# Two owner loads per pair inside the products, a last group placed in two rounds, tile sums spread out: layer 1's expert blocks on one Trainium2 core

## The chip, the cores and the metric

One core of a Trainium2 chip. The metric is the device time of one execution in microseconds (us): for the kernel before, the median of three runs is 1576.02 us (1575.77 to 1577.85). Engines: PE (TensorE; PEld its weight loads), DVE (VectorE), ACT (ScalarE), POOL (GpSimd), SP (SyncE, which here only issues DMAs). Each works through its own list of instructions in order and meets the others at semaphores.

## The reference, cut to what matters

Two decoder layers over 16 x 128 rows of 256 numbers: each an attention, a cross attention and a mixture of experts, each behind a layer norm and added to `x`. The change touches the last of the six parts only, layer 1's experts:

```python
scores = softmax(x @ classifier_weight.T)                 # 40 experts, 32 real and 8 "zero"
_, topk_idx = top_k(scores + e_score_correction_bias, 6)
topk_w = take_along_axis(scores, topk_idx) * 2.5
out0 = x * (weight of the chosen zero experts)
for each of the 32 real experts:
    gate, up = split(x @ Wgu.T, 2)                        # 128 + 128 columns
    out = out + we[:, None] * (silu(gate) * up @ Wd.T)
x = x + out
```

## The kernel before

All activations `xs` (16 tiles T of 128 rows x 256) stay on the chip. Layer 1's experts are two blocks of code, each closed by a barrier of all engines.

**`dispatch`** (L1784) takes the tiles in four groups of four. For a group, DVE normalizes, PE makes the logits, DVE picks six experts a row (`picks`, L1875), PE counts with matmuls how many earlier rows chose the same expert (L2026 to L2032), DVE works out the row of the buffer `sent` for each choice (`places`, L1905), and POOL scatters the rows there with 24 indirect DMAs (L1862), one a tile and choice. `sent` consists of blocks of 128 rows that belong to one expert each; `settle` (L1944) keeps the counts and the list of owners, and then the shares `pw`. Between them DVE makes the low halves of the weights (`low_weights`, L1939).

**`silu_blocks`** (L2038) takes the 128 blocks in 64 pairs m. All four compute engines have fixed lists in which a pair is a step. PE's step (L2244 to L2251) is: `turn(m+3)` transposes a pair's rows; `first(m+2)` makes 12 products with the gate and up weights; `second(m)` makes 6 products with the down weights; `turn_h(m+1)` transposes the hidden rows. Weights stand as high and low bf16 parts, so each product is made of three. Which expert's weights a block uses is read at run time: `owner(b)` (L2189) is a `value_load` of one number into a register of PE's queue, from which the addresses of the weights are computed. In a step two are loaded: one between the halves of `first` (L2211), one behind it (L2214). `second(m)` waits for `lo`, the low part of the hidden rows (`low_h`, L2117), and ACT copies its result out (`out_rows`, L2165) before it goes on to `silu` (L2155) and `high_h` (L2161) of later pairs.

SP stores each pair to `back` (L2089). POOL gathers the results of a group's tiles (L2103), six indirect DMAs a tile, once as many pairs are stored (`done`, L2046) as the group's rows can reach: 28, 40, 52 and 64. DVE adds them into `xs` (`combined`, L2121), three a pair, from six pairs behind `done` on; what is left comes behind the loop. A block of its own then stores `xs` in four DMAs (L2399 to L2405).

Of the kernel before, what the change touches and what calls it, by code (L numbers as in the profile page):

```python
# [5 lines left out]
P = 128  # L6
# [1767 lines left out]
def dispatch_buffers(ctx, nc, sent):  # L1774

    def sb(n, s, d=F32):
        return ctx.enter_context(nc.sbuf_tensor(f"m1_{n}", s, d))

    s = named_semaphores(ctx, nc, "m1", "w_hi w_lo w_in0 w_in1 w_in2 scattered0 scattered1 scattered2 scattered3")
    return dict(s=s, place=sb("place", [P, NT, 8], mybir.dt.int32), pw=sb("pw", [P, NT, TOP1]), owner=sb("owner", [1, NB1], mybir.dt.int32),  # L1780
                wh=sb("wh", [P, NR1, 3 * C], BF16), wl=sb("wl", [P, NR1, 3 * C], BF16),
                sent=sent, back=nc.dram_tensor("back1", (NB1 * P, C), F32, kind="Internal").ap())


def dispatch(nc, K, xs, R, M, w_dram):
# [5 lines left out]
    ROWS = NB1 * P  # L1791
    AHEAD = 3
    with ExitStack() as ctx:
# [39 lines left out]
        scattered = [M["s"][f"scattered{g}"] for g in range(NG)]  # L1833
        block = ctx.enter_context(nc.Block())

        def over_tiles(ap):
            return ap.unsqueeze(1).to_broadcast([P, TG, NR])
# [11 lines left out]
        @block.gpsimd  # L1849
        def _(pool):  # L1850
            pool.iota(index_i[:], pattern=[[1, NR]], base=0, channel_multiplier=0).then_inc(S["iotas"], 1)
            pool.iota(block_i[:], pattern=[[0, 1]], base=0, channel_multiplier=1).then_inc(S["iotas"], 1)
            pool.iota(steps_i[:], pattern=[[P, NT]], base=0, channel_multiplier=0).then_inc(S["iotas"], 1)
            norm_pool(pool, S, Bs[0], K, 0)
            pool.wait_ge(K["s"]["cleared"], 16 * 2 * NG)
            for g in range(NG):
                if g + 1 < NG:
                    norm_pool(pool, S, Bs[(g + 1) % 2], K, g + 1)
                pool.wait_ge(S["placed"], g + 1)
                for t in range(TG):  # L1860
                    for c in range(TOP):
                        pool.indirect_dma_start(  # L1862
                            out=M["sent"], out_offset=bass.IndirectOffsetOnAxis(ap=M["place"][:, g * TG + t, c:c + 1], axis=0),
                            in_=Bs[g % 2]["xn"][:, t, :], in_offset=None, bounds_check=ROWS - 1,
                            oob_is_err=False).then_inc(scattered[g], 16)
            for g in range(NG):
                pool.wait_ge(scattered[g], 16 * TG * TOP)

        @block.vector
        def _(dve):  # L1870
# [34 lines left out]
            def places(g):  # L1905
                dve.wait_ge(S["counted"], g + 1)
                dve.tensor_scalar(cap[:], nb[:], float(P), None, ALU.mult)
                dve.tensor_tensor(cnt2[:], cnt[:], tot[:], ALU.add)
                link(dve.tensor_tensor(r[:], rank[:], over_tiles(cnt[:]), ALU.add))
                dve.tensor_tensor(lt[:], r[:], over_tiles(cap[:]), ALU.is_lt)  # L1910
                link(dve.tensor_tensor(more[:], cnt2[:].unsqueeze(2).to_broadcast([P, NR, NT]),
                                       steps[:].unsqueeze(1).to_broadcast([P, NR, NT]), ALU.is_gt))
                link(dve.tensor_reduce(nb2[:], more[:], AX.X, ALU.add))
                link(dve.tensor_tensor(new[:], nb2[:], nb[:], ALU.subtract))
                src, dst, other = new, e0, e1
                w = 1
                while w < NR:
                    dve.tensor_copy(dst[:, 0:w], src[:, 0:w])
                    link(dve.tensor_tensor(dst[:, w:], src[:, w:], src[:, 0:NR - w], ALU.add))
                    src, dst, other = dst, other, dst  # L1920
                    w *= 2
                incl = src
                link(dve.tensor_scalar(end[:], incl[:], sofar[:], None, ALU.add))
                link(dve.tensor_tensor(base[:], end[:], new[:], ALU.subtract))
                dve.tensor_tensor(off[:], base[:], nb[:], ALU.subtract)
                link(dve.scalar_tensor_tensor(out=d[:], in0=last[:], scalar=1.0, in1=base[:], op0=ALU.add, op1=ALU.subtract))
                link(dve.tensor_tensor(k1[:], lt[:], over_tiles(d[:]), ALU.mult))
                link(dve.tensor_tensor(k2[:], k1[:], over_tiles(off[:]), ALU.add))
                link(dve.scalar_tensor_tensor(out=k3[:], in0=k2[:], scalar=float(P), in1=r[:], op0=ALU.mult, op1=ALU.add))
                link(dve.scalar_tensor_tensor(out=k1[:], in0=k3[:], scalar=1.0, in1=sel[:], op0=ALU.add, op1=ALU.mult))  # L1930
                link(dve.tensor_scalar(key[:], k1[:], -1.0, None, ALU.add))
                for t in range(TG):
                    op = dve.max(p8[:, t, :], key[:, t, :])
                link(op)
                link(dve.tensor_scalar(miss[:], p8[:], 0.0, float(ROWS + 1), ALU.is_lt, ALU.mult))
                link(dve.tensor_tensor(far8[:], p8[:], miss[:], ALU.add))
                dve.tensor_copy(M["place"][:, g * TG:(g + 1) * TG, :], far8[:]).then_inc(S["placed"], 1)

            def low_weights(es):  # L1939
                for e in es:  # L1940
                    dve.wait_ge(M["s"]["w_hi"], e + 1)
                    dve.tensor_tensor(M["wl"][:, e, :], stage[:, e % 3, :], M["wh"][:, e, :], ALU.subtract).then_inc(M["s"]["w_lo"], 1)

            def settle(g):  # L1944
# [12 lines left out]
                if g == NG - 1:  # L1957
                    op.then_inc(S["own_ready"], 1)
                else:
                    link(op)  # L1960
                link(dve.tensor_tensor(eq[:], key[:].unsqueeze(2).to_broadcast([P, TG, TOP, NR]),
# [7 lines left out]
                link(op)  # L1969

# [10 lines left out]
            for g in range(NG):  # L1981
                picks(g)
                if g:
                    low_weights(split_of(g)[:AHEAD])
                places(g)
                settle(g)
                low_weights(split_of(g)[AHEAD if g else 0:])
# [17 lines left out]
        def _(pe):  # L2005
            pe.wait_ge(K["s"]["weights"], 16 * K["n_weights"])
            for g in range(NG):
# [16 lines left out]
                if g >= 1:  # L2024
                    pe.wait_ge(S["placed"], g)
                for t in range(TG):  # L2026
                    for b in range(t):
                        pe.matmul(rank[:, t, :], K["all1"][:], sel[:, b, :], start=(b == 0), stop=False)
                    pe.matmul(rank[:, t, :], K["earlier"][:], sel[:, t, :], start=(t == 0), stop=True)
                for t in range(TG):  # L2030
                    op = pe.matmul(tot[:], K["all1"][:], sel[:, t, :], start=(t == 0), stop=(t == TG - 1))
                op.then_inc(S["counted"], 1)  # L2032
# [4 lines left out]
def silu_blocks(nc, K, xs, M):  # L2037
# [6 lines left out]
    done = [((TOP1 * GT * (g + 1) - NR1) // P + NR1 + 1) // 2 for g in range(NG)]  # L2044
    with ExitStack() as ctx:  # L2045
# [31 lines left out]
        def _(sp):  # L2077
# [5 lines left out]
            for m in range(NP + NX):  # L2083
# [3 lines left out]
                if m >= NX:  # L2087
                    sp.wait_ge(S["y_out"], m - NX + 1 + 2)
                    sp.dma_start(two(M["back"][2 * (m - NX) * P:2 * (m - NX + 1) * P, :]), yr[:, m % NY]).then_inc(stored[m % NY], 16)  # L2089

        @block.gpsimd
        def _(pool):
            pool.memset(got[:], 0.0).then_inc(S["cleared"], 1)
            pool.wait_ge(S["cleared"], 1)
            for T in range(NT):
                g, t = T // TG, T % TG
                if t == 0:
                    for b in range(NY):
                        pool.wait_ge(stored[b], 16 * ((done[g] - b + NY - 1) // NY))
                if g >= 1:  # L2100
                    pool.wait_ge(S["summed"], (T - TG + 1) * TOP1)
                for c in range(TOP1):
                    pool.indirect_dma_start(out=got[:, t, c, :], out_offset=None, in_=M["back"][0:2 * done[g] * P, :],  # L2103
                                            in_offset=bass.IndirectOffsetOnAxis(ap=M["place"][:, T, c:c + 1], axis=0),
                                            bounds_check=2 * done[g] * P - 1, oob_is_err=False).then_inc(arrived[t], 16)

        @block.vector
        def _(dve):
# [27 lines left out]
            for m in range(NP):  # L2136
# [5 lines left out]
                ready = sum(m >= d + 6 for d in done) * TG * TOP1  # L2142
# [40 lines left out]
        def _(pe):  # L2183
# [17 lines left out]
            def first(m):  # L2201
                pe.wait_ge(S["xlo"], m + 3)
                pe.wait_ge(S["prod"], m + 1)
                for a in range(2):
# [6 lines left out]
                    if a == 0:  # L2211
                        owner(2 * m + 2)
                op.then_inc(S["gu"], 1)
                owner(2 * m + 3)  # L2214
# [8 lines left out]
            def second(m):  # L2223
                pe.wait_ge(S["lo"], m + 3)
                pe.wait_ge(S["y_out"], m + 1)
                for a in range(2):
                    for n, (h, w) in enumerate(((hh, "wh"), (hh, "wl"), (hl, "wh"))):
                        op = pe.matmul(py[m % 2][:, a, :], h[:, m % 2, a, :], part(w, es[2 * m + a], KC * C), start=(n == 0), stop=(n == 2))  # L2228
                op.then_inc(S["used"], 1)

            pe.wait_ge(M["s"]["w_lo"], NR1)
            owner(0)
            owner(1)
# [22 lines left out]
NB1 = (NT * TOP1 * P - NR1) // P + NR1 + 1  # L2256
IN_LINEAR = 8
# [19 lines left out]
def decoder(nc, A, out):  # L2277
    with ExitStack() as ctx:
# [115 lines left out]
        with ExitStack() as m:  # L2394
            M1 = dispatch_buffers(m, nc, sent1)
            dispatch(nc, K, xs, R1, M1, A["L1_ffn_w"])
            silu_blocks(nc, K, xs, M1)

        with nc.Block() as block:  # L2399
            @block.sync  # L2400
            def _(sp):
                s = K["s"]
                for g in range(NG):
                    sp.dma_start(out[g * TG:(g + 1) * TG].rearrange("b t c -> t b c"),
                                 xs[:, g * TG:(g + 1) * TG, :]).then_inc(s["stored"], 16)  # L2405
                sp.wait_ge(s["stored"], 16 * NG)
# [55 lines left out]
```

## Time and profile before

| what | us |
|---|---|
| median of three runs | 1576.02 |
| the profiled execution | 1580.72 |
| its span | 1579.0 |
| POOL's scatters of the last group, first to last start | 1258.65 to 1289.74 |
| first product of the first and the last `second` | 1315.09 and 1523.87 |
| POOL's last gather starts | 1560.12 |
| first of the final stores | 1570.33 |

Times in rows are counted from the span's start, in the one profiled execution. A group of `xN` is N instructions in a row; in square brackets stands how long the engine was idle ahead, and what ended that ("issue": nothing that the profile shows). PE's ends are modelled: starts of products in full flow lie 0.11 us apart, though each is shown as 0.27 long. POOLq and PEldq are what an engine's queue does by itself, such as loading a register.

### The profile page before, as it was taken

Reading aid. Unit: us, or ns where it says so; the run is one execution under the profiler, and the core shown is the slowest. Engines: PE = TensorE matmul, PEld = TensorE weight load, DVE = VectorE, ACT = ScalarE, POOL = GpSimd, SP = SyncE. Lnnn points to the kernel's source line nnn. Section 1 sums busy time; section 2 is a strip of 40 time slices with the busy share of each in tenths; the row PEclk is TensorE's granted clock in tenths of the full one; section 3 lists DMA queues with packets and bytes.
Section 4 is the critical chain, followed back from the end, with each engine's and each line's share of the span. In section 5 each row is a group of like instructions: output and inputs, shape, how many; then the busy total and the mean of one; then the engine's idle time right before and its main releaser. Section 6 shows DMA issues by size and latency. Waiting matters only on the chain. (4 is left out here: it accounts for less than half of the span.)

```text
span 1579.0 us, 28960 instructions
## 1 busy us (share of the span) xinstructions
PE 1076.1 (68%) x8711; PEld 818.0 (52%) x8712; DVE 850.8 (54%) x2060; ACT 666.0 (42%) x2342; POOL 704.7 (45%) x837
## 2 busy tenths in 40 slices
PE   4785888764699999837888548886211108888840
PEld 2553666552588898725666336665211106666630
DVE  1534676563465555427886636654477713447652
ACT  1221777620345454415666247765022204444420
POOL 2774555416686000036774425433077750026564
PEclk9899999955799999958999969997655559999975
DMA  8225133102343111030000236650154424567743
GB/s 284 73 83 165 61 120 120 61 1 87 114 141 106 53 50 43 34 92 28 27 27 1 68 59 115 107 95 17 54 179 149 157 85 150 160 178 231 220 146 101
DMA packets 129756, 159.44 MB, mean 101 GB/s; under 512 B 13648, under 2 KB 106126, under 8 KB 129664
## 3 DMA queue, kind: packets, MB, share of 16 engines
q1 hardware_dynamic: 114816, 119.68, 26.9%
q0 software_dynamic: 14848, 38.59, 7.8%
q8 instruction: 51, 0.84, 0.2%
q14 instruction: 41, 0.34, 0.1%
HBM read 88.72 MB, written 72.88 MB: 102 GB/s over the span
## 5 line engine op out<-in xcount | busy, mean ns | idle before, releaser
L2103 POOL DMA_INDIRECT se_got<-back,m_place x96 | 98.9, 1031 | 156.1 <-DMA back<-se_yr 123.5
L1862 POOL DMA_INDIRECT sent<-rt_n_xn,m_place x96 | 103.3, 1076 | 53.5 <-issue 28.0
L1065 ACT ACTIVATE ha_p<-ha_sc,ha_nm 128x128 f32<-128x128 f32 x256 | 92.1, 411 | 70.0 <-PE ha_tp L1163 49.2
L924 POOL TENSOR_TENSOR ha_p<-ha_p,ha_rz 128x512 f32<-128x512 f32 x64 | 65.3, 1041 | 114.5 <-DVE ha_rz L959 114.5
L445 POOL DMA_INDIRECT sa_got<-back_rows,place x32 | 32.9, 1027 | 179.2 <-POOLq L32 170.5
L1649 DVE TENSOR_TENSOR gb_hb<-gb_ph,sp_b 128x512 f32<-128x512 f32 x92 | 63.6, 692 | 89.9 <-PE gb_ph L1733 88.0
L608 ACT ACTIVATE sa_p<-sa_sc,sa_nm 128x128 f32<-128x128 f32 x256 | 91.1, 392 | 37.4 <-DVE sa_nm L489 33.8
L608 ACT ACTIVATE xa_p<-xa_sc,xa_nm 128x128 f32<-128x128 f32 x256 | 91.1, 393 | 26.9 <-PE xa_tp L693 15.5
L1733 PE MATMUL gb_ph<-gb_xh,sp_wh 128*128 128x256 bf16 x368 | 101.5, 276 | 0.7 <-issue 0.7
L1733 PE MATMUL gb_ph<-gb_xl,sp_wh 128*128 128x256 bf16 x368 | 101.5, 276 | 0.0
L1733 PE MATMUL gb_ph<-gb_xh,sp_wl 128*128 128x256 bf16 x368 | 101.5, 276 | 0.0
L436 POOL TENSOR_TENSOR xa_p<-xa_p,xa_rz 128x512 f32<-128x512 f32 x64 | 65.1, 1044 | 66.7 <-DVE xa_rz L493 66.7
L436 POOL TENSOR_TENSOR sa_p<-sa_p,sa_rz 128x512 f32<-128x512 f32 x64 | 67.1, 1071 | 50.8 <-DVE sa_rz L493 50.7
L1683 ACT ACTIVATE gb_hf<-gb_hb 128x512 f32<-128x512 f32 x92 | 57.8, 629 | 75.5 <-DVE gb_hb L1649 75.5
L2169 ACT ACTIVATE se_yr<-se_py 128x512 f32<-128x512 f32 x64 | 38.2, 597 | 110.0 <-PE se_py L2228 110.0
L2115 DVE TENSOR_TENSOR se_hf<-se_sg,se_pg 128x256 f32<-128x256 f32 x64 | 26.9, 422 | 90.0 <-ACT se_sg L2159 89.6
L1653 DVE TENSOR_TENSOR gb_hl<-gb_hf,gb_hh 128x512 bf16<-128x512 f32 x92 | 73.1, 794 | 0.6 <-ACT gb_hh L1685 0.6
L2208 PE MATMUL se_pg<-m_wh,se_xh 128*128 x256 | 70.6, 276 | 1.3 <-DVE se_xl L2111 0.7
L1747 PE MATMUL gb_py<-sp_wh,gb_hh 128*128 x368 | 70.3, 273 | 0.3 <-DVE gb_hl L1653 0.3
L1747 PE MATMUL gb_py<-sp_wl,gb_hh 128*128 x368 | 70.2, 273 | 0.0
L1747 PE MATMUL gb_py<-sp_wh,gb_hl 128*128 x368 | 70.2, 273 | 0.0
L2208 PE MATMUL se_pg<-m_wh,se_xl 128*128 x256 | 70.1, 274 | 0.0
(397 smaller groups left out, 3329.6 us busy)
## 6 DMA issues: line engine op xcount, KB each, us to landing
sent<-sp_zero SPq DMA_DIRECT2D x8, 2048.0 KB, 8.0
se_xr<-sent SPq DMA_DIRECT2D x64, 256.0 KB, 3.1
back<-se_yr SPq DMA_DIRECT2D x64, 256.0 KB, 3.3
rt_stage<-in_L_ffn_w SPq DMA_DIRECT2D x32, 384.0 KB, 3.9
sp_stage<-in_L_ffn_w SPq DMA_DIRECT2D x32, 256.0 KB, 2.7
sp_stage<-in_L_ffn_w POOLq DMA_DIRECT2D x32, 256.0 KB, 3.0
sent_rows<-sp_zero SPq DMA_DIRECT2D x1, 5888.0 KB, 19.2
gb_xr<-sent_rows SPq DMA_DIRECT2D x23, 256.0 KB, 2.8
```

The costliest lines, as they stand in the source:

```text
L436: pool.tensor_tensor(p[:, b], p[:, b], rz[:, b, :].unsqueeze(2).to_broadcast([P, 4, P]), ALU.mult).then_inc(S["scaled"], 1)
L608: op = act.activation(p[:, b, j, :], sc[b][:, j, :], ACT.Exp, bias=nm[:, b, j:j + 1], accum_out=z[:, b, j:j + 1])
L924: pool.tensor_tensor(p[:, b], p[:, b], rz[:, b, :].unsqueeze(2).to_broadcast([P, 4, P]), ALU.mult).then_inc(S["scaled"], 1)
L1065: op = act.activation(p[:, b, j, :], sc[b][:, j, :], ACT.Exp, bias=nm[:, b, j:j + 1], accum_out=z[:, b, j:j + 1])
L1649: dve.tensor_tensor(hb[:, u % 2], ph[u % 4][:], b1, ALU.add).then_inc(S["biased"], 1)
L1653: dve.tensor_tensor(hl[:, u % 4], hf[:, u % 2], hh[:, u % 4], ALU.subtract).then_inc(S["lo"], 1)
L1683: act.activation(hf[:, u % 2], hb[:, u % 2], ACT.Gelu_apprx_tanh)
L1733: op = pe.matmul(ph[u % 4][:, j, :], W[w][:, bass.ds(e * 2, 1), at:at + P].rearrange("p a n -> p (a n)"), x[:, m % 4, kc, :], start=(n == ...
L1747: op = pe.matmul(py[m % 2][:, a * C:(a + 1) * C], h[:, u % 4, j, a * P:(a + 1) * P], W[w][:, bass.ds(e * 2 + 1, 1), at:at + C].rearrange(" ...
L1862: pool.indirect_dma_start(out=M["sent"], out_offset=bass.IndirectOffsetOnAxis(ap=M["place"][:, g * TG + t, c:c + 1], axis=0), in_=Bs[g % 2 ...
L2103: pool.indirect_dma_start(out=got[:, t, c, :], out_offset=None, in_=M["back"][0:2 * done[g] * P, :], in_offset=bass.IndirectOffsetOnAxis(a ...
L2208: op = pe.matmul(pg[m % 2][:, a, :], x[:, m % 2, kc, a, :], part(w, es[2 * m + a], kc * C), start=(n == 0), stop=(n == 3 * KC - 1))
```

## The change

1. `ROUNDS` (new) lists rounds as group, first and last tile: three groups as before, and the last in two rounds of two tiles. `places`, `settle`, the counting matmuls, the scatters and their semaphores go by rounds; the shares are split off `settle` and made once a group.
2. `done` goes by rounds: 28, 40, 52, 58, 64 pairs. POOL gathers tiles 12 and 13 once 58 pairs are stored.
3. DVE may sum a round's first tile from 4 pairs behind its `done`, each next tile 3 pairs later.
4. Owners: six are loaded ahead of the loop; in a step one stays between the halves of `first` (from m = 2 on), the other goes between the halves of `second`, for a block five ahead.
5. The final stores become 16 DMAs of a tile each in `silu_blocks`, each behind its tile's sums; the block of code for them is gone.

```diff
+ROUNDS = [(0, 0, 4), (1, 0, 4), (2, 0, 4), (3, 0, 2), (3, 2, 4)]
...
-                pool.wait_ge(S["placed"], g + 1)
-                for t in range(TG):
+                pool.wait_ge(S["placed"], k + 1)
+                for t in range(a, b):
...
-            for g in range(NG):
-                picks(g)
-                if g:
-                    low_weights(split_of(g)[:AHEAD])
-                places(g)
-                settle(g)
-                low_weights(split_of(g)[AHEAD if g else 0:])
+            for k, (g, a, b) in enumerate(ROUNDS):
+                if a == 0:
+                    picks(g)
+                    if g:
+                        low_weights(split_of(g)[:AHEAD])
+                places(k, g, a, b)
+                settle(k)
+                if b == TG:
+                    shares(g)
+                    low_weights(split_of(g)[AHEAD if g else 0:])
...
-    done = [((TOP1 * GT * (g + 1) - NR1) // P + NR1 + 1) // 2 for g in range(NG)]
+    done = [((TOP1 * P * (g * TG + b) - NR1) // P + NR1 + 1) // 2 for g, _, b in ROUNDS]
+    round_of = [k for k, (_, a, b) in enumerate(ROUNDS) for _ in range(a, b)]
...
+            for T in range(NT):
+                sp.wait_ge(S["summed"], (T + 1) * TOP1)
+                sp.dma_start(out[T], xs[:, T, :]).then_inc(K["s"]["stored"], 16)
+            sp.wait_ge(K["s"]["stored"], 16 * NT)
...
-                ready = sum(m >= d + 6 for d in done) * TG * TOP1
+                ready = sum(m >= done[k] + 4 + 3 * (T - round_of.index(k)) for T, k in enumerate(round_of)) * TOP1
...
-                    if a == 0:
+                    if a == 0 and m >= 2:
                         owner(2 * m + 2)
                 op.then_inc(S["gu"], 1)
-                owner(2 * m + 3)
...
                         op = pe.matmul(py[m % 2][:, a, :], h[:, m % 2, a, :], part(w, es[2 * m + a], KC * C), start=(n == 0), stop=(n == 2))
+                    if a == 0:
+                        owner(2 * m + 7)
...
-            owner(0)
-            owner(1)
+            for b in range(6):
+                owner(b)
```

On PE, in a step of the loop: the end of `first` (`se_pg`) and the start of `second` (`se_py`). TENSOR_LOAD with the two ISA rows is one owner load; a single ISA or REGISTER_ALU row computes an address of weights. Before:

```order
L2208 MATMUL se_pg<-m_wl,se_xh 128x256
L2208 MATMUL se_pg<-m_wh,se_xl 128x256
L2191 TENSOR_LOAD m_owner
L2191 ISA x2
L2228 ISA
L2228 MATMUL se_py<-m_wh,se_hh 128x256
L2228 REGISTER_ALU
L2228 MATMUL se_py<-m_wl,se_hh 128x256
L2228 MATMUL se_py<-m_wh,se_hl 128x256
L2228 ISA
L2228 MATMUL se_py<-m_wh,se_hh 128x256
```

And in the changed kernel, at the same place:

```order
L2224 MATMUL se_pg<-m_wl,se_xh 128x256
L2224 MATMUL se_pg<-m_wh,se_xl 128x256
L2243 ISA
L2243 MATMUL se_py<-m_wh,se_hh 128x256
L2243 REGISTER_ALU
L2243 MATMUL se_py<-m_wl,se_hh 128x256
L2243 MATMUL se_py<-m_wh,se_hl 128x256
L2207 TENSOR_LOAD m_owner
L2207 ISA x2
L2243 ISA
L2243 MATMUL se_py<-m_wh,se_hh 128x256
```

The load moves past three products and past the wait for `lo`, which the first ISA row of `second` carries. The step has as many rows as before.

On DVE, in the last group of `dispatch`, behind the owners' update (`rt_own`). Before, the shares follow:

```order
L1955 TENSOR_REDUCE rt_own<-rt_o 128x1
L1956 TENSOR_TENSOR rt_own<-rt_own 128x1
L1961 TENSOR_TENSOR rt_eq<-rt_key,rt_p 128x768
L1963 TENSOR_TENSOR rt_eq<-rt_eq,rt_rw 128x768
L1964 TENSOR_REDUCE m_pw<-rt_eq 128x24
```

In the changed kernel the second round's `places` stands there, on half as many columns a row:

```order
L1952 TENSOR_REDUCE rt_own<-rt_o 128x1
L1953 TENSOR_TENSOR rt_own<-rt_own 128x1
L1909 TENSOR_SCALAR rt_cap<-rt_nb 128x32
L1910 TENSOR_TENSOR rt_cnt<-rt_cnt,rt_tot 128x32
L1911 TENSOR_TENSOR rt_r<-rt_rank,rt_cnt 128x64
L1912 TENSOR_TENSOR rt_lt<-rt_r,rt_cap 128x64
```

The shares and the last five low weights follow behind that round.

## Rows read from the trace of the kernel before

**Rows 1.** The page's head.

```profile
span 1579.0 us, 28960 instructions
```

**Rows 2.** Chain that ended last, in order of time: start, us, what.

```profile
1315.09 0.83 PE se_py L2228 x6
...
1484.85 0.83 PE se_py L2228 x6
...
1565.17 0.48 DVE xs L2127
```

**Rows 3.** Timeline of one step: start, length, engine, line, instruction, [idle before].

```profile
1396.21 0.27 PE L2208 MATMUL se_pg<-m_wh,se_xl 128*128 x1
...
1396.35 0.28 PE L2208 MATMUL se_pg<-m_wh,se_xh 128*128 x1
...
1396.52 0.42 DVE L2119 TENSOR_TENSOR se_hl<-se_ph,se_hh 128x256 bf16<-128x256 f32 x1
...
1396.90 0.27 PE L2208 MATMUL se_pg<-m_wh,se_xl 128*128 x1
...
1397.59 0.28 PE L2228 MATMUL se_py<-m_wh,se_hh 128*128 x1 [0.41 <-issue]
```

**Rows 4.** Timeline of the first step without owner loads, pair 60 to 61.

```profile
1516.01 0.28 PE L2228 MATMUL se_py<-m_wh,se_hh 128*128 x1 [0.68 <-issue]
...
1516.93 0.60 ACT L2169 ACTIVATE se_yr<-se_py 128x512 f32<-128x512 f32 x1 [1.88 <-PE se_py L2228]
...
1518.17 0.42 DVE L2119 TENSOR_TENSOR se_hl<-se_ph,se_hh 128x256 bf16<-128x256 f32 x1
...
1518.73 0.28 PE L2228 MATMUL se_py<-m_wh,se_hh 128*128 x1 [0.37 <-DVE se_hl L2119]
```

**Rows 5.** The first two owner loads: ns min/median/max, first and last start.

```profile
L2191 PEldq TENSOR_LOAD <-m_owner x2: 300/302/305, 1300.9 to 1301.6; - x2
```

**Rows 6.** POOL's timeline: gathers that begin and end the last two groups.

```profile
1492.81 1.00 POOL L2103 DMA_INDIRECT se_got<-back,m_place  x1 [11.06 <-DMA back<-se_yr]
...
1523.42 1.00 POOL L2103 DMA_INDIRECT se_got<-back,m_place  x1 [0.30 <-issue]
...
1529.03 1.00 POOL L2103 DMA_INDIRECT se_got<-back,m_place  x1 [4.61 <-DVE xs L2127]
...
1560.12 1.00 POOL L2103 DMA_INDIRECT se_got<-back,m_place  x1 [0.30 <-issue]
```

**Rows 7.** Landing: the third group's 24 gathers, then the store of pair 51.

```profile
DMA to landing us min/median/max: 3.0/3.2/3.2
...
DMA to landing us min/median/max: 5.1/5.1/5.1
```

**Rows 8.** POOL's queue at the ends of `silu_blocks` and `dispatch`: ns, start.

```profile
L2045 POOLq DRAIN  x1: 24308/24308/24308, 1544.7 to 1544.7; - x1
...
L1793 POOLq DRAIN  x1: 7890/7890/7890, 1292.2 to 1292.2; - x1
```

**Rows 9.** SP's queue in the last block: issue of the stores, end of waiting.

```profile
L2404 SPq DMA_DIRECT2D out<-xs x4: 378/768/1310, 1570.3 to 1572.4; - x4
...
L2399 SPq COMPARE_BRANCH  x1: 38/38/38, 1577.9 to 1577.9; - x1
```

**Rows 10.** `dispatch`, last group: timeline, then scatters with DVE busy and idle; last, PE's start in `silu_blocks`.

```profile
1250.47 0.17 DVE L1907 TENSOR_SCALAR rt_cap<-rt_nb 128x32 f32<-128x32 f32 x1
...
1257.67 0.18 DVE L1937 CAST m_place<-rt_far 128x32 int32<-128x32 f32 x1
...
1258.65 0.99 POOL L1862 DMA_INDIRECT sent<-rt_n_xn,m_place  x1 [2.03 <-DVE m_place L1937]
...
L1862 POOL DMA_INDIRECT sent<-rt_n_xn,m_place x9: 975/987/1487, 1258.6 to 1269.8; - x9
...
L1862 POOL DMA_INDIRECT sent<-rt_n_xn,m_place x15: 974/976/1256, 1271.5 to 1289.7; - x15
...
1304.03 0.69 PE L2198 MATMUL se_px<-ident,se_xr 128*128 128x128 f32 x2 [44.07 <-DMA se_xr<-sent]
```

More of the change, by code:

```diff
@@ L1777, in sb @@
         return ctx.enter_context(nc.sbuf_tensor(f"m1_{n}", s, d))
-    s = named_semaphores(ctx, nc, "m1", "w_hi w_lo w_in0 w_in1 w_in2 scattered0 scattered1 scattered2 scattered3")
+    s = named_semaphores(ctx, nc, "m1", "w_hi w_lo w_in0 w_in1 w_in2 " + " ".join(f"scattered{k}" for k in range(len(ROUNDS))))
     return dict(s=s, place=sb("place", [P, NT, 8], mybir.dt.int32), pw=sb("pw", [P, NT, TOP1]), owner=sb("owner", [1, NB1], mybir.dt.int32),
@@ L1791, in dispatch @@
     ROWS = NB1 * P
+    LAST = len(ROUNDS) - 1
     AHEAD = 3
@@ L1832, in dispatch, with over_tiles @@
         w_in = [M["s"][f"w_in{b}"] for b in range(3)]
-        scattered = [M["s"][f"scattered{g}"] for g in range(NG)]
+        scattered = [M["s"][f"scattered{k}"] for k in range(len(ROUNDS))]
         block = ctx.enter_context(nc.Block())
-        def over_tiles(ap):
-            return ap.unsqueeze(1).to_broadcast([P, TG, NR])
+        def over_tiles(ap, n):
+            return ap.unsqueeze(1).to_broadcast([P, n, NR])
         def split_of(g):
@@ L1864, in _ @@
                             in_=Bs[g % 2]["xn"][:, t, :], in_offset=None, bounds_check=ROWS - 1,
-                            oob_is_err=False).then_inc(scattered[g], 16)
-            for g in range(NG):
-                pool.wait_ge(scattered[g], 16 * TG * TOP)
+                            oob_is_err=False).then_inc(scattered[k], 16)
+            for k, (g, a, b) in enumerate(ROUNDS):
+                pool.wait_ge(scattered[k], 16 * (b - a) * TOP)
         @block.vector
@@ L1903, in picks, with places @@
                 link(dve.tensor_scalar(rw[:], wt[:], R["scale"], None, ALU.mult))
-            def places(g):
-                dve.wait_ge(S["counted"], g + 1)
+            def places(k, g, a, b):
+                s, n = slice(a, b), b - a
+                dve.wait_ge(S["counted"], k + 1)
                 dve.tensor_scalar(cap[:], nb[:], float(P), None, ALU.mult)
                 dve.tensor_tensor(cnt2[:], cnt[:], tot[:], ALU.add)
-                link(dve.tensor_tensor(r[:], rank[:], over_tiles(cnt[:]), ALU.add))
-                dve.tensor_tensor(lt[:], r[:], over_tiles(cap[:]), ALU.is_lt)
+                link(dve.tensor_tensor(r[:, s], rank[:, s], over_tiles(cnt[:], n), ALU.add))
+                dve.tensor_tensor(lt[:, s], r[:, s], over_tiles(cap[:], n), ALU.is_lt)
                 link(dve.tensor_tensor(more[:], cnt2[:].unsqueeze(2).to_broadcast([P, NR, NT]),
@@ L1926, in places, with settle @@
                 link(dve.scalar_tensor_tensor(out=d[:], in0=last[:], scalar=1.0, in1=base[:], op0=ALU.add, op1=ALU.subtract))
[L1927 to L1932, printed above, removed]
+                link(dve.tensor_tensor(k1[:, s], lt[:, s], over_tiles(d[:], n), ALU.mult))
+                link(dve.tensor_tensor(k2[:, s], k1[:, s], over_tiles(off[:], n), ALU.add))
+                link(dve.scalar_tensor_tensor(out=k3[:, s], in0=k2[:, s], scalar=float(P), in1=r[:, s], op0=ALU.mult, op1=ALU.add))
+                link(dve.scalar_tensor_tensor(out=k1[:, s], in0=k3[:, s], scalar=1.0, in1=sel[:, s], op0=ALU.add, op1=ALU.mult))
+                link(dve.tensor_scalar(key[:, s], k1[:, s], -1.0, None, ALU.add))
+                for t in range(a, b):
                     op = dve.max(p8[:, t, :], key[:, t, :])
                 link(op)
[L1935 to L1944, printed above, removed]
+                link(dve.tensor_scalar(miss[:, s], p8[:, s], 0.0, float(ROWS + 1), ALU.is_lt, ALU.mult))
+                link(dve.tensor_tensor(far8[:, s], p8[:, s], miss[:, s], ALU.add))
+                dve.tensor_copy(M["place"][:, g * TG + a:g * TG + b, :], far8[:, s]).then_inc(S["placed"], 1)
+            def settle(k):
                 dve.tensor_scalar(any_[:], new[:], 0.0, None, ALU.is_gt)
@@ L1956, in settle @@
                 op = dve.tensor_tensor(own[:], own[:], own1[:], ALU.add)
-                if g == NG - 1:
+                if k == LAST:
                     op.then_inc(S["own_ready"], 1)
@@ L1960, in settle, with shares @@
                     link(op)
+            def shares(g):
                 link(dve.tensor_tensor(eq[:], key[:].unsqueeze(2).to_broadcast([P, TG, TOP, NR]),
@@ L1969, in settle, with low_weights @@
                 link(op)
+            def low_weights(es):
+                for e in es:
+                    dve.wait_ge(M["s"]["w_hi"], e + 1)
+                    dve.tensor_tensor(M["wl"][:, e, :], stage[:, e % 3, :], M["wh"][:, e, :], ALU.subtract).then_inc(M["s"]["w_lo"], 1)
             dve.wait_ge(S["iotas"], 3)
@@ L1980, in _ @@
             norm_stats(dve, S, Bs[0], xs, 0)
-            for g in range(NG):
-                picks(g)
-                if g:
-                    low_weights(split_of(g)[:AHEAD])
-                places(g)
-                settle(g)
-                low_weights(split_of(g)[AHEAD if g else 0:])
+            for k, (g, a, b) in enumerate(ROUNDS):
+                if a == 0:
[7 more added lines that the diff above has]
+                    low_weights(split_of(g)[AHEAD if g else 0:])
             dve.wait_ge(S["own_turned"], 1)
@@ L2023, in _, with silu_blocks @@
                 pe.wait_ge(S["chosen"], g + 1)
[L2024 to L2032, printed above, removed]
+                for k, (gk, first, end) in enumerate(ROUNDS):
+                    if gk != g:
+                        continue
+                    if k >= 1:
+                        pe.wait_ge(S["placed"], k)
+                    for t in range(first, end):
+                        for b in range(first, t):
+                            pe.matmul(rank[:, t, :], K["all1"][:], sel[:, b, :], start=(b == first), stop=False)
+                        pe.matmul(rank[:, t, :], K["earlier"][:], sel[:, t, :], start=(t == first), stop=True)
+                    for t in range(first, end):
+                        op = pe.matmul(tot[:], K["all1"][:], sel[:, t, :], start=(t == first), stop=(t == end - 1))
+                    op.then_inc(S["counted"], 1)
             pe.wait_ge(S["own_ready"], 1)
             pe.transpose(row[:], own[:], K["ident"][:]).then_inc(S["own_turned"], 1)
-def silu_blocks(nc, K, xs, M):
+def silu_blocks(nc, K, xs, M, out):
     NP = NB1 // 2
@@ L2095, in _ @@
             for T in range(NT):
-                g, t = T // TG, T % TG
-                if t == 0:
+                k, t = round_of[T], T % TG
+                if T == 0 or round_of[T - 1] != k:
                     for b in range(NY):
-                        pool.wait_ge(stored[b], 16 * ((done[g] - b + NY - 1) // NY))
-                if g >= 1:
+                        pool.wait_ge(stored[b], 16 * ((done[k] - b + NY - 1) // NY))
+                if T >= TG:
                     pool.wait_ge(S["summed"], (T - TG + 1) * TOP1)
                 for c in range(TOP1):
-                    pool.indirect_dma_start(out=got[:, t, c, :], out_offset=None, in_=M["back"][0:2 * done[g] * P, :],
+                    pool.indirect_dma_start(out=got[:, t, c, :], out_offset=None, in_=M["back"][0:2 * done[k] * P, :],
                                             in_offset=bass.IndirectOffsetOnAxis(ap=M["place"][:, T, c:c + 1], axis=0),
-                                            bounds_check=2 * done[g] * P - 1, oob_is_err=False).then_inc(arrived[t], 16)
+                                            bounds_check=2 * done[k] * P - 1, oob_is_err=False).then_inc(arrived[t], 16)
         @block.vector
@@ L2396, in decoder @@
             dispatch(nc, K, xs, R1, M1, A["L1_ffn_w"])
[L2397 to L2406, printed above, removed]
+            silu_blocks(nc, K, xs, M1, out)
 def kernel(**inputs):
```

2 lines of the change are left out of this document (1 added, 1 removed).

## The prediction

> **What bounds the kernel now.** I read the chain that ended last first. From the first pair of `silu_blocks` to the end it runs through PE's products, then through POOL's gathers and the last sums, with little else. The product of pair 0 starts at 1315.09 and that of pair 51 at 1484.85 [rows 2]: 169.76 us for 51 pairs, 3.33 a pair. Up to pair 60, at 1516.01 [rows 4], it is 200.92 / 60 = 3.35.
>
> Then I looked into one step [rows 3]. Products in full flow start 0.11 us apart. A step has 24 (12 in `first`, 6 in `second`, 4 and 2 transposes), which makes 2.6 us of the 3.33. The rest is at the owner loads. The one between the halves of `first` costs almost nothing: 1396.21 to 1396.35, 0.14 instead of 0.11, so 0.03. The one behind `first` costs much: 1396.90 to 1397.59, 0.69 instead of 0.11, so 0.58. PE does not wait for data there: the low half that `second` needs was ready at 1396.52 + 0.42 = 1396.94. One load takes the queue about 0.7 us (two in a row start at 1300.9 and 1301.6 [rows 5]). PE's queue works in order, so while it loads it issues no products, and PE lives on those already issued.
>
> What the step costs without loads is seen at the very end, from pair 60 to 61 [rows 4]: 1518.73 - 1516.01 = 2.72 us. There PE does wait for data, and the chain of that wait is a loop through three engines: `second` starts, ACT copies its result out 0.92 later, and from there (1516.93) `silu`, `high_h` and DVE's `low_h` take until 1518.59; the next `second` starts 0.14 after that. So 2.72 us is the least that a step can take in this order of ACT, and it contains the whole of `second`.
>
> Last the tail [rows 6, 8, 9]. POOL issues 24 gathers for tiles 8 to 11 from 1492.81 on and is done with them at 1523.42 + 1.00. It then waits until 1529.03 for the last pair's store (the row names DVE's sums, but the four sums that it needs were made long before), and issues 24 more, one per 1.3 us, until 1561.12. The sums end at 1565.17 + 0.48 = 1565.65, but the block closes with POOL's drain, 1544.7 + 24.3 = 1569.0, that is 7.9 after the last gather. `dispatch` closes the same way, with 7.9. Only then come the four stores, at 1570.3, and SP stops waiting at 1577.9.
>
> **The change part by part.** All terms are against the profiled execution, 1580.72 us with a span of 1579.0 [rows 1]; the median shown is 4.7 lower, and I carry the difference over to it.
>
> *Final stores: -7.9.* The last tile's store can start at the last sum, 4.5 us after the last gather's end, and POOL's drain runs until 7.9 after it, so there are 3.4 us to hide 128 KB. The issue takes 0.4 [rows 9]. No row shows a store of this size; landings lay between 3.0 and 5.1 [rows 7]. With 3.0 it is just hidden, with 5.1 it shows 2.1. I take 0, since the gathers of 3.0, as this store, were small transfers with nothing else moving. What goes is the stretch from 1570.3 to the end, 8.7 us, but for the closing of the outer semaphores, which still follows: 1579.0 - 1577.9 = 1.1 less one barrier, some 0.8. 8.7 - 0.8 = 7.9; between -7.9 and -5.9. The other 15 stores lie beside the gathers and cost nothing.
>
> *Last group's gathers: -4.3.* The 12 for tiles 12 and 13 need 58 pairs, whose stores are there some 20 us before POOL gets to them. So they follow tile 11's at once: 1523.42 + 1.30 = 1524.7 instead of 1529.03. The 12 for tiles 14 and 15 then start at 1540, when the last pair has been stored for 11 us. POOL goes without a break, and everything behind it moves by 4.3. From here the gathers of tile 8 alone set the end: a delay of pair 51's store counts in full, one of later pairs does not count.
>
> *Placing in two rounds: -0.2.* `places` took 7.4 us (1250.47 to 1257.85) [rows 10]. With half the columns I estimate 0.6 less (six operations of 128 columns at 64, half of the four searches), so the first scatter comes 0.6 earlier. The second round adds a `settle` and a `places`, 8.5 us on DVE by the same rows, with the shares and five low weights queued behind. Cover: the first 12 scatters, at 1.28 us, take 15.4; the rest of DVE's list then ends near 1280, and scatters run until 1290 with 7.9 of drain behind. But POOL's scatters are slower while DVE works: nine took 11.2 us from the first start to the last beside it (1.40 a step), 15 took 18.2 without (1.30). Six or seven more beside DVE at 0.1 give back 0.4 to 0.6. Between -0.6 and +1.
>
> The Trainium skill, "SBUF — State Buffer", section "SBUF: two separate sides" (the "DVE blocks DMA" trap), speaks against the second round: POOL cannot write a DMA's descriptors while DVE holds the shared port, and section "A bandwidth-pool intuition that's wrong" there names 620 ns growing to 3100. By that, seven scatters would lose 2.5 each, an estimate of 17 us from that page. The trace does not agree: beside DVE the longest here was 1.49 us.
>
> *Six loads at the start: -0.1.* Four more before the first transposes, at 0.65, end at about 1304.9; the rows came at 1304.03, so +0.9. The first two `first` then carry no loads: one gap of 0.58 and two small ones go ahead of `second(0)`, and the load behind `first(2)` goes too. I put it at -0.1, between -0.6 and +0.9.
>
> *The loads of the step: +0.03 a pair, +1.5 up to pair 51.* This is the heart, and I expect nothing from it. The load behind `first` goes, with its gap of 0.58. But it comes back inside `second`, at the worst place: the first ISA row of `second` carries the wait for `lo`, so PE's queue has issued nothing beyond it. It then issues three products, and loads. PE is through with three in 0.33. The price of that gap has two ends: 0.03, as between the halves of `first`, where a long run of products had been issued ahead, and 0.65, the whole load. I take 0.56, as the place is nearest to the gap of 0.58, which also had little issued ahead. Now `second` is the part that stands in the loop through ACT. Stretching it by 0.56 makes that loop 2.72 + 0.56 = 3.28, and `lo` comes later by just what the removed gap had left. The queue's own list, on the other side, has as many rows as before, and it filled 3.33 a pair without waiting. So a step is the longer of 3.28 and 3.33, and since the two now meet at a wait that resets the queue's lead, some of the queue's stumbles add to the loop rather than vanish. I take 3.36; the bounds are 3.28 (stumbles hidden in the wait) and 3.44 (all of them on top, 0.16 a pair, the mean 3.33 against the best steps' 3.2). Over 51 pairs +1.5, from -2.5 to +5.6.
>
> *The store of pair 51: +0.5*, since `out_rows` stands behind the stretched `second`.
>
> *Sums four pairs behind instead of six: +0.5.* Tile 8's sixth gather started at 1492.81 + 5 x 1.30 = 1499.3 and landed 3.2 later [rows 6, 7], 1502.5. Four pairs behind means step 56, whose sums came up at about 1500.8 (1484.85 + 5 x 3.33, less 0.6): 1.7 late, with DVE's list, and so `product` and `low_h`, behind it. That was a slow store, 5.1; for the two groups before, with usual stores, the first tile is within half a microsecond. Later tiles have 3 pairs (10 us) for 6 gathers (7.9). Only what happens before pair 51's store counts: 0 to +4.
>
> Sum: -7.9 - 4.3 - 0.2 - 0.1 + 1.5 + 0.5 + 0.5 = **-10.0**, so 1576.0 - 10 = **1566 us**. Worst ends together give about +2, best ends -16; its own range is 1561 to 1573.
>
> **The rivals.** A: the loads become hidden. Against it stands the wait in front of `second`; for it, the 0.03 at the other load between halves. A step would go down to 2.72 - 2.8, 0.55 x 51 = 28 less before pair 51's store, on top of -12.2 at the end: 1536. The rule of the Trainium skill, "TensorE: Matmul & The Clock Gate", section "Architectural detail: the array is 16× 32×32, not 1× 128×128", that TensorE's queue holds 64 instructions, is on this side: a queue so deep would cover a load. The trace agrees only where nothing holds the queue up ahead of the load. Chance 0.07.
>
> B, the other side: the gap in `second` is not given back. If the three-engine loop is longer than in the step without loads (DVE then had no `low_x` and the gathers were fewer), a step becomes 3.33 + 0.56 = 3.89. Tile 8's gathers start 29 later; the last pair's store, at 1562, comes after tile 11's gathers (1553) but not tile 13's (1569), so POOL ends near 1585, 24 later, less 7.9: 1592. It decides from 12.2 / 51 = 0.24 a pair. For it: at 3.28 the loop has almost no slack. Against: its parts are measured with all work of ACT but `high_x`, which is idle room there. Chance 0.06.
>
> C: DVE stands at the gathers in every group. For it: the 1.7 at tile 8. Each stall of 2 to 4 us before pair 51, twice, plus a last store that is not hidden: +5 to +8, 1572 to 1574. Chance 0.15.
>
> **How the numbers follow.** Forecast 0.72, A 0.07, C 0.15, B 0.06. A measurement of this kernel can tell 0.2%, 3.2 us, from no change. The forecast and A are faster; C goes half to faster and half to the same, and a little of the forecast's upper end comes to the same too. Faster 0.85, same 0.09, slower 0.06. The range for 8 in 10 leaves out A and B and reaches over C and the best ends: 1557 to 1574.
>
> **What would show it.** Right: steps of 3.3 to 3.4 us; the gap of 0.69 between `first` and `second` down to about 0.15, and one of 0.65 between the halves of `second`; `second` waiting for DVE's `low_h`; no break between tile 11's and tile 12's gathers; the span ending about 2 us after POOL's drain, which ends 7.9 after the last gather. Wrong: steps under 3.2 (A) or over 3.5 (B), DVE waiting for gathers amid the loop for more than 2 us a group (C), or stores landing after the drain.

## The result, and the profile after

The changed kernel takes 1587.71 us (median of 7 runs, 1582.41 to 1590.71), the kernel before 1577.85 in the same comparison. The ratio is 1.0056 (95% interval 1.0041 to 1.0072): slower by 0.56%, where I had forecast 1566 us and faster.

The profiled execution took 1589.07 us; its page begins:

```profile
span 1587.1 us, 28997 instructions
```

That is 8.1 us longer than [rows 1]. First the loop. The timeline of PE has the first product of `second` of pair 0 and of pair 51:

```profile
1315.87 0.27 PE L2243 MATMUL se_py<-m_wh,se_hh 128*128 x1
...
1505.00 0.27 PE L2243 MATMUL se_py<-m_wh,se_hh 128*128 x1
```

189.13 us for 51 steps, 3.71 each, against 169.76 in [rows 2]: 19.4 us more, and this is more than the whole loss. Two steps in a row on the timeline (start, length, engine, line, instruction, idle before) show where:

```profile
1380.95 0.47 SPq L2101 DMA_DIRECT2D back<-se_yr  x1
...
1381.75 0.28 PE L2243 MATMUL se_py<-m_wh,se_hh 128*128 x1
...
1381.98 0.27 PE L2243 MATMUL se_py<-m_wh,se_hl 128*128 x1
...
1382.68 0.28 PE L2243 MATMUL se_py<-m_wh,se_hh 128*128 x1 [0.43 <-issue]
...
1383.28 0.60 ACT L2185 ACTIVATE se_yr<-se_py 128x512 f32<-128x512 f32 x1 [1.69 <-PE se_py L2243]
...
1384.28 0.47 SPq L2101 DMA_DIRECT2D back<-se_yr  x1
...
1384.52 0.42 DVE L2135 TENSOR_TENSOR se_hl<-se_ph,se_hh 128x256 bf16<-128x256 f32 x1
...
1384.98 0.27 PE L2224 MATMUL se_pg<-m_wh,se_xl 128*128 x1
...
1385.16 0.28 PE L2243 MATMUL se_py<-m_wh,se_hh 128*128 x1
...
1385.39 0.27 PE L2243 MATMUL se_py<-m_wh,se_hl 128*128 x1
...
1386.41 0.28 PE L2243 MATMUL se_py<-m_wh,se_hh 128*128 x1 [0.75 <-issue]
...
1387.01 0.60 ACT L2185 ACTIVATE se_yr<-se_py 128x512 f32<-128x512 f32 x1 [2.09 <-PE se_py L2243]
```

The old gap of 0.69 between `first` and `second` is gone (1384.98 to 1385.16: 0.18). The gap inside `second` is 0.70 in the first step and 1.02 in the second; over all 61 steps that have a load there, it is 0.6 to 0.7 in 14 and 0.8 to 1.4 in 47, 1.02 on average. `out_rows` follows 1.53 and 1.85 after the start of `second`, instead of 0.92 [rows 4], and the next step comes 3.41 and 3.69 later. The groups by line, cut to the loads inside these two `second`s, and then all loads of the changed kernel (ns min/median/max, first and last start) show what differs:

```profile
L2207 PEldq TENSOR_LOAD <-m_owner x1: 319/319/319, 1381.9 to 1381.9; - x1
...
L2207 PEldq TENSOR_LOAD <-m_owner x1: 672/672/672, 1385.3 to 1385.3; - x1
...
L2207 PEldq TENSOR_LOAD <-m_owner x128: 295/308/1048, 1301.5 to 1538.9; - x128
```

The register load itself is longer: 0.32 us and 0.67, at worst 1.05, where [rows 5] had 0.30. Of the 128 loads, 48 took over 0.4 us; 47 of these lie inside `second`.

The other terms. POOL's timeline, as [rows 6]: tile 8's first gather, tile 11's last, tile 12's first, the last.

```profile
1513.52 1.00 POOL L2119 DMA_INDIRECT se_got<-back,m_place  x1 [14.89 <-DVE xs L2143]
...
1543.68 1.00 POOL L2119 DMA_INDIRECT se_got<-back,m_place  x1 [0.30 <-issue]
1544.98 0.99 POOL L2119 DMA_INDIRECT se_got<-back,m_place  x1 [0.30 <-issue]
...
1576.15 1.00 POOL L2119 DMA_INDIRECT se_got<-back,m_place  x1 [0.30 <-issue]
```

The first row names DVE's sums, but those it needs were made by 1484.3; the store of pair 51, issued at 1507.9, landed at 1512.6. There is no break between tile 11 and tile 12. Then the end, in groups by line (as [rows 8, 9]): the last tile's store and its landing, the end of SP's wait, POOL's drain.

```profile
L2104 SPq DMA_DIRECT2D out<-xs x1: 332/332/332, 1581.7 to 1581.7; - x1
...
DMA to landing us min/median/max: 1.9/1.9/1.9
...
L2057 SPq COMPARE_BRANCH  x1: 38/38/38, 1583.6 to 1583.6; - x1
...
L2057 POOLq DRAIN  x1: 24180/24180/24180, 1560.9 to 1560.9; - x1
```

The store has landed by 1583.6, POOL's drain ends at 1585.1, and the program 2.0 later. `dispatch`'s last group, as [rows 10]: the first round's `places`, the first and the last scatter, the owners' last step.

```profile
1251.80 0.17 DVE L1909 TENSOR_SCALAR rt_cap<-rt_nb 128x32 f32<-128x32 f32 x1
...
1259.60 0.98 POOL L1863 DMA_INDIRECT sent<-rt_n_xn,m_place  x1 [1.76 <-DVE m_place L1939]
...
1281.47 0.27 DVE L1996 CAST m_owner<-rt_row 1x128 int32<-1x128 f32 x1
...
1290.37 0.97 POOL L1863 DMA_INDIRECT sent<-rt_n_xn,m_place  x1 [0.30 <-issue]
```

### The profile page after: what moved, and what is told of

It reads as the page before. It is cut to its first block and busy times, and to the rows that moved or that the text cites. A ratio compares the mean times of both kernels' runs of the same rounds, so it can differ in the third digit from the quotient of the medians.

```text
span 1587.1 us, 28997 instructions
## 1 busy us (share of the span) xinstructions
PE 1078.8 (68%) x8707; PEld 816.5 (51%) x8708; DVE 856.0 (54%) x2101; ACT 665.9 (42%) x2342; POOL 701.9 (44%) x837
## 5 line engine op out<-in xcount | busy, mean ns | idle before, releaser
L2224 PE MATMUL se_pg<-m_wl,se_xh 128*128 x256 | 70.2, 274 | 0.0
```

The source lines that it names most:

```text
L2224: op = pe.matmul(pg[m % 2][:, a, :], x[:, m % 2, kc, a, :], part(w, es[2 * m + a], kc * C), start=(n == 0), stop=(n == 3 * KC - 1))
```

## The experiments

The theory from the two traces: a register load that starts 0.7 to 1.1 us after the issue of a pair's store waits for something, some 0.75 instead of 0.30. PE's program fixes that distance. The end of `turn` releases SP, which issues the load of the next rows and 0.41 later the store; PE meanwhile makes the 12 products of `first` and three of `second`, and so comes to the register load 0.9 to 1.1 after the store in 53 of 60 steps. The load behind `first` used to start 0.4 to 0.7 after it. The rivals: it is the load of rows that holds the register load, or its place behind the wait, or DVE's `low_x` beside it, or another part of the change. PE's clock is not among them: from pair 0 to pair 51 it was granted at 1.00 in both traces.

| kernel | us | ratio to before (95%) | step, pairs 0 to 51 | register loads over 0.4 us |
|---|---|---|---|---|
| before | 1577 to 1580 | | 3.33 | 8 of 128 |
| changed | 1587.7 | 1.0056 (1.0041 to 1.0072) | 3.71 | 48 of 128 |
| e1 | 1564.6 | 0.9930 (0.9903 to 0.9957) | 3.30 | 3 of 128 |
| e2 | 1599.8 | 1.0147 (1.0129 to 1.0166) | 3.73 | 50 of 128 |
| e3 | 1565.6 | 0.9927 (0.9904 to 0.9950) | 3.37 | 10 of 128 |
| e4 | 1594.7 | 1.0104 (1.0084 to 1.0124) | 3.62 | 60 of 128 |
| e5 | 1548.6 | 0.9795 (0.9765 to 0.9826) | 3.03 | (two registers each) |
| e6 | 1571.4 | 0.9946 (0.9924 to 0.9968) | 3.48 | 51 of 128 |
| e7 | 1549.7 | 0.9801 (0.9775 to 0.9827) | 3.02 | 3 of 128 |
| e8 | 1570.6 | 0.9925 (0.9897 to 0.9953) | 3.40 | 13 of 128 |
| e9 | 1536.6 | 0.9737 (0.9719 to 0.9755) | 2.75 | (two registers each) |

Steps are the starts of `second` of pair 0 and 51 on the timeline, over 51; loads are counted over the whole trace.

**e1: the changed kernel with the old places of the loads.**

```diff
-                    if a == 0 and m >= 2:
+                    if a == 0:
                         owner(2 * m + 2)
                 op.then_inc(S["gu"], 1)
+                owner(2 * m + 3)
...
-                    if a == 0:
-                        owner(2 * m + 7)
...
-            for b in range(6):
-                owner(b)
+            owner(0)
+            owner(1)
```

> The changed kernel, with the two owner loads of a step at their old places (between the halves of first and behind first; two ahead of the loop). Theory 1 (all that was lost was lost at the load inside second): steps of 3.33 us again, the gains of the tail (-7.9, -4.3) and of the placing stay; 1578 - 12 = 1566 us. Theory 2 (the earlier sums or the six loads ahead slow the loop too): steps over 3.5 us, 1575 us or more.

Theory 1 holds: 1564.6 us, 12.8 below before. The parts other than the loads together bring what was forecast of them.

**e2: the kernel before with only the loads' new places** (the same lines the other way).

> The kernel before, with only the owner loads at their new places. Theory 1: steps of 3.7 us, the register load inside second at 0.75 us in two of three steps, POOL's last group of gathers about 20 us later; 1597 us. Theory 2 (the loss needs the rest of the change too): steps near 3.35 and 1577 to 1580 us.

1599.8 us, steps of 3.73: the placement alone costs the loop 20 us.

**e3 and e4: SP issues store and load of rows in the other order,** in the changed kernel and in the kernel before, nothing else.

```diff
             for m in range(NP + NX):
-                if m + NX < NP:
-                    sp.wait_ge(S["turned"], m + 1)
-                    load(m + NX)
                 if m >= NX:
                     ...
+                if m + NX < NP:
+                    sp.wait_ge(S["turned"], m + 1)
+                    load(m + NX)
```

> The changed kernel; SP issues a pair's store ahead of the next load of rows, not behind it, so that a store starts some 0.4 us earlier against PE's step. Theory 1 (a register load that starts 0.9 to 1.05 us behind a store's issue takes 0.75 us instead of 0.30): the load inside second then starts 1.3 or more behind the store and takes 0.30; gap 0.62, steps 3.3 to 3.4 us, 1568 us. Rival (the load of rows does it): rows are then issued 0.94 ahead of it, the load stays at 0.75, 1587 us. Rival (its place behind the wait for lo, or DVE's low_x beside it, does it): stays at 0.75, 1587 us.

> The kernel before, with the same exchange on SP and nothing else. Theory 1: the register load behind first, 0.45 to 0.6 us behind the store's issue so far, comes to 0.85 to 1.0 behind it and takes 0.75; steps of 3.75 us, 1577 + 20 = 1597 us. Both rivals: it stays at 0.30, steps of 3.33, 1577 us.

One exchange of two DMAs makes the one 22 us faster (1565.6) and the other 17 slower (1594.7). e3's timeline of a store and the gap inside `second`:

```profile
1384.92 0.37 SPq L2098 DMA_DIRECT2D back<-se_yr  x1
...
1386.33 0.27 PE L2243 MATMUL se_py<-m_wh,se_hl 128*128 x1
...
1387.01 0.28 PE L2243 MATMUL se_py<-m_wh,se_hh 128*128 x1 [0.41 <-issue]
```

and its register load in that gap, by line:

```profile
L2207 PEldq TENSOR_LOAD <-m_owner x1: 302/302/302, 1386.2 to 1386.2; - x1
```

It starts 1.3 after the store and takes 0.30, though the place behind the wait and DVE beside it are the same. In e4, timeline:

```profile
1384.78 0.37 SPq L2086 DMA_DIRECT2D back<-se_yr  x1
...
1385.84 0.27 PE L2208 MATMUL se_pg<-m_wh,se_xl 128*128 x1
...
1386.81 0.28 PE L2228 MATMUL se_py<-m_wh,se_hh 128*128 x1 [0.69 <-issue]
```

and by line the load behind `first` in that step:

```profile
L2191 PEldq TENSOR_LOAD <-m_owner x1: 597/597/597, 1385.7 to 1385.7; - x1
```

0.9 after the store it takes 0.60, and the gap is 0.97 instead of 0.69 [rows 3]. All 60 loads there take over 0.4 us. The load of rows is not the cause: in e3 it precedes the register load by 0.95, in e4 by 0.5, in the changed kernel by 1.35. Over the six traces of before, changed and e1 to e4, by the time since the last store's issue (the 54 loads ahead of the first store are left out, none of them long):

| since the store's issue, us | loads | over 0.4 us |
|---|---|---|
| under 0.7 | 113 | 0 |
| 0.7 to 1.1 | 178 | 160 |
| 1.1 to 1.5 | 69 | 14 |
| over 1.5 | 354 | 5 |

The 19 long loads in the last two rows have something else in common: each starts at most 1.25 us after POOL issued a gather. Of the loads in these two rows, 185 have a gather issued in the 1.3 us before, and 19 of them are long; of the other 238 none is.

**e8: what of the store.** The first 8 of a block's 128 rows go at the old time, the rest once `first` is through; the store's semaphores are waited for at twice the count.

```diff
-                    sp.dma_start(two(M["back"][2 * (m - NX) * P:2 * (m - NX + 1) * P, :]), yr[:, m % NY]).then_inc(stored[m % NY], 16)
+                    rows_out = two(M["back"][2 * (m - NX) * P:2 * (m - NX + 1) * P, :])
+                    sp.dma_start(rows_out[0:8], yr[0:8, m % NY]).then_inc(stored[m % NY], 16)
+                    sp.wait_ge(S["gu"], min(m, NP))
+                    sp.dma_start(rows_out[8:P], yr[8:P, m % NY]).then_inc(stored[m % NY], 16)
```

> The changed kernel; a store's first 8 rows of each block are issued at the old time, the other 120 rows only once first is through, about when the load inside second starts. If the bulk of a store's transfer holds the register load: it takes 0.30 us, gap 0.62, steps 3.37 us, 1569 us (the store of pair 51 comes 1.4 later). If the issue of a store as such holds it: still 0.75, steps of 3.7 us, 1588 us.

The amount stored counts, not the issue as such. The first piece is issued at 1386.21 in one step and the register load inside `second`, 0.95 later, reads by line:

```profile
L2210 PEldq TENSOR_LOAD <-m_owner x1: 305/305/305, 1387.2 to 1387.2; - x1
```

Of 49 loads 0.8 to 1.1 after a store's small piece, one was long (0.41). But a store does not hold a load for its whole length either. In e3 the stores land 2.3 us after their issue, by line over all of them:

```profile
DMA to landing us min/median/max: 2.1/2.3/4.9
```

The loads inside `second` come 1.3 after that issue, while the store is under way, and 50 of 60 stay under 0.4; the other ten are among the 19 beside gathers. So the slow stretch lies early in the transfer. e8 has 11 more long loads, those between the halves of `first`, 1.6 to 1.8 after the large piece; all of them lie in the part of the loop in which POOL gathers.

**e6 and e7: the register loads without the two instructions that test their bounds,** in the changed kernel and in e1 (`value_load(...)` becomes `values_load_multi_w_load_instructions(...)` with the bounds declared).

> The changed kernel, loads at its new places, but the two instructions behind each register load that test its bounds (0.34 us together with their gaps) are left out. Theory 1 (the load inside second stretches the loop through ACT by its whole length): its mean gap of 1.02 us falls to 0.68, steps from 3.71 to 3.37 us, 1587 - 17 = 1570 us. Rival (the collision with the store alone counts, since the queue has other slack): gap and step fall by less than 0.1, 1583 us or more.

> The kernel of e1 without the two bounds instructions behind each of its two loads. Theory 1 (the queue's list sets 3.30): 2 x 0.34 less, 2.62 us of list, so the loop through ACT takes over: 2.75 to 2.95 us a step, 1540 to 1548 us. Rival: 3.3 us, 1564 us.

e6: the gap falls from 1.02 to 0.78 and the step from 3.71 to 3.48, so the gap inside `second` stands in the loop at full length; 1571.4 us. The gap did not fall by the whole 0.34: the loads inside `second` took 0.72 on average, where the changed kernel's took 0.67, which explains 0.05 of the missing 0.10. The rest is open. e7: the median step is 2.75, so the queue did set 3.30. The mean is 3.02, by stops that e5 shows too.

**e5: e1 with one load for both owners of a step,** and without the tests of its bounds, as in e7: two edits to the queue's work at once.

```diff
-                        owner(2 * m + 2)
-                op.then_inc(S["gu"], 1)
-                owner(2 * m + 3)
+                        owners(2 * m + 2)
+                op.then_inc(S["gu"], 1)
```

> The kernel of e1 (the changed kernel with the loads at the old places), but one load per step fetches both owners into two registers, between the halves of first, and its bounds are declared, not tested by instructions. Theory 1 (in the kernel before and in e1 PE's queue sets the step, 3.30 us, of which two loads of 0.64 are 1.28): one load of about 0.45 leaves the queue 2.5 to 2.6 us of work; the loop through ACT, 2.72 us without loads, becomes the bound: steps of 2.75 to 2.85 us, some 25 us earlier at pair 51, 1540 us. Rival (3.3 us is set by something else than the queue, such as ACT, DVE and the tables of pairs): steps stay at 3.3 and the time at 1564 us.

1548.6: half of the expectation held. The median step is 2.73, at the bound of [rows 4], but three steps of 6.8 to 8.2 us are new. With the tests gone, the single load adds nothing that this comparison shows: e7, with two loads a step, has 2.75 and 1549.7 us, and the same stops. What DVE waited for in the loop (us in total, times, longest):

```profile
DVE xs L2143 <- DMA se_got<-back,m_place: 13.7, 3, 5.3
```

**e9: e5 with the sums from 7 pairs behind, not 4.**

```diff
-                ready = sum(m >= done[k] + 4 + 3 * (...)
+                ready = sum(m >= done[k] + 7 + 3 * (...)
```

> The kernel of e5 (one load a step for both owners, 2.73 us its median step, but three long stops of 7 to 8 us where DVE stands at the first tile's gathers of a group), with each round's first tile summed from 7 pairs behind its done, not 4. Theory 1 (the stops are the sums four pairs behind: a store lands some 6.5 us after its pair, six gathers take 7.9 and the landing 3, 17.4 us, which is 6.4 steps of 2.73): no stop in the loop, a mean step of 2.75 to 2.8, pair 51 some 14 us earlier, POOL's gathers without a break to the end; 1535 us. Rival (the stops come from something else, such as POOL's pace): the mean step stays near 3.03 and the time at 1548 us.

1536.6 us, 2.6% below before. DVE waits for no gather in the loop. Pair 0 and 51:

```profile
1311.41 0.27 PE L2247 MATMUL se_py<-m_wh,se_hh 128*128 x1
...
1451.63 0.28 PE L2247 MATMUL se_py<-m_wh,se_hh 128*128 x1
```

Two loads without tests, with sums from 7 pairs behind, were not run. So what e9 shows is the gain of less work for the queue together with later sums; that the loads must also be joined is not shown.

## Why the prediction was wrong, point by point

**What bounds the kernel: right.** Without loads the step is 2.72, with one load for both owners and no tests 2.75 (e9). With two loads and their tests the queue sets 3.3; without the tests the median step is 2.75 (e7 against e1).

**The loads of the step: wrong, and this is the step that failed.** I priced the load inside `second` by the gap of 0.58, took 0.56, and put its upper end at 0.65, "the whole load", from two loads ahead of the loop. I took for granted that a load lasts as long at the new place as at the old one. Measured are 1.02 - 0.11 = 0.91. By my own formula that gives 2.72 + 0.91 = 3.63, and measured were 3.71; the rest, 0.08, lies within the 0 to 0.16 that I had left for the queue's stumbles. Where the load is undisturbed the formula and my value held: in e3 the gap is 0.69 on average, that is 0.58 more than 0.11, and the step 3.37, against 3.36. So the mechanism was right and its largest term mis-sized: +19.4 up to pair 51 instead of +1.5.

The two loads that I priced it by stand ahead of the loop, with no stores about. The trace of before held the warning: 8 of its 128 loads took over 0.4 us, five of them 0.7 to 1.1 after a store's issue. One is this, on SP's timeline the store:

```profile
1502.93 0.37 SPq L2089 DMA_DIRECT2D back<-se_yr  x1
```

and by line the register load 0.93 later:

```profile
L2191 PEldq TENSOR_LOAD <-m_owner x1: 683/683/683, 1503.9 to 1503.9; - x1
```

**Rival B** came true in its sign, and in the point from which it decides: 0.24 us a pair is where the loop eats the 12.2 of the tail, and it was 0.38. Its cause was not the one given. The three-engine loop is not longer: e5 and e9 have a median step of 2.73 with `low_x` and the gathers in it. The gap is. So its 1592 was 4 us too much. **Rival A**'s 1536 us was reached by e9, but by less work for the queue and later sums, and not by hiding the loads in their new place: undisturbed, e1's places and the new ones give the same time (1564.6 and 1565.6). The queue depth that spoke for it did not help behind the wait for `lo`, as the gaps above show.

**Final stores: right.** From the last gather's start to the end it was 18.9 us [rows 6] and is 10.9: -7.9.

**Last group's gathers: right.** From tile 8's first gather to the last it was 67.3 and is 62.6: -4.7 against -4.3.

**Placing: right.** From `rt_cap` to the last scatter it was 39.3 [rows 10] and is 38.6: -0.7, within -0.6 to +1 but for 0.1. The longest scatter of the group beside DVE took 1.73 us.

**Start: right.** From the last scatter to pair 0's `second` it was 25.35 and is 25.50.

**Store of pair 51: right.** From its `second` to tile 8's first gather it was 8.0 and is 8.5.

**Sums: right for this kernel, at 0 instead of 0.5.** DVE waited for no gather in the loop, neither with steps of 3.7 us nor with those of 3.30 in e1. Rival C was real all the same: at 2.73 us a step four pairs are too few (e5), seven are enough (e9).

The sum: 19.4 + 0.5 + 0.15 - 0.7 - 4.7 - 7.9 = 6.8, and 1.3 that this execution was later when it came to `rt_cap`, ahead of all that changed in the timeline: 8.1.

## What to carry to other kernels

When an instruction is moved, look at what its new neighbours in time do to its duration, not at its duration where it was: here one exchange of two DMAs decides about 20 us. Price a step by the spread of the same instruction over the whole trace; a few long ones that nothing explains may be a sign of something that it shares with others. And where an engine's queue is the bound, less work in it pays (here the tests of the loads' bounds, 0.55 us of the median step), and another order of the same work did not.

## What the runs showed of the hardware

- A register load from SBUF, 0.30 us, took 0.74 (median; up to 1.06) in 160 of 178 cases where it started 0.7 to 1.1 us after the issue of a store of 256 KB. Later than 1.1 us after a store, only loads beside POOL's gathers were long, 19 of 185. Which part of the path they share is open, and so is what let the other 18 of the 178 through.
- Two registers in one load take 0.545 us (median of 64), 0.245 more than one. The Trainium skill, "Runtime: NRT & Kernel Launch", section "Instruction fetch mechanics", gives about 200 ns for each register, and section "Terms" there describes such loads as loads from HBM. The 0.245 here, from SBUF, is near that.
- In e5, PE ran at half its clock after 5.3 us without a product, and its products then started 0.21 us apart instead of 0.11. The windows (us, busy us and instructions of PE, PEld, DVE, ACT, POOL, then PE's granted clock) show the last 2.4 us of the stop, the 3 us after it at the level of 1.2 GHz, and a stretch at 2.4:

```profile
1402.60:1405.00 2.40, 0.05 (x1) 0.06 (x1) 2.32 (x6) 0.00 (x0) 1.79 (x3) 0.52 0.56 180
1405.00:1408.00 3.00, 3.00 (x15) 2.49 (x16) 2.36 (x6) 1.42 (x4) 2.39 (x3) 0.50 0.14 47
1412.00:1420.00 8.00, 7.99 (x72) 6.63 (x70) 6.53 (x16) 4.63 (x12) 6.17 (x7) 1.00 0.88 245
```
